# Three early loads issued by ScalarE instead of SyncE, and two warm-up matmuls fewer, in an audio tower kernel on eight cores

### Which function is being tuned?

```python
# x (128, 250, 256)
def tok(x, conv_w, conv_b, ln1_g, ln1_b, ln2_g, ln2_b):
    xp = x.reshape(B, T // 2, 2, C)                       # 125 tokens of 2 frames
    fused = jnp.einsum('btkc,ock->bto', xp, conv_w) + conv_b
    fused = _layernorm(fused, ln1_g, ln1_b)
    y = jax.nn.gelu(fused + jnp.mean(xp, axis=2), approximate=False)
    return _layernorm(y, ln2_g, ln2_b)

h = tok(x, ...)
h = h + attn(_layernorm(h), qk, ov)        # causal softmax(h qk h^T / 16) h ov
h = h + ffn(_layernorm(h), w_gate, w_up, w_down)
# ffn: activations quantised to 8 bits by row, weights to -1, 0, 1;
# down(silu(gate(x)) * up(x))
return h
```

### What does the change do?

ScalarE issues three loads, the first sequence of x, the bias and ln1, ahead of its first step. SyncE issues the others, with the order second half of the weights, second sequence, b1, and then as before. The warm-up has 9 matmuls in place of 11. No step of an engine's list is moved.

```diff
--- before.py
+++ after.py
@@ -40,7 +40,7 @@
 UT_BUFS = 3
 FFN_BUFS = 3
 RING = 4
-WARMUPS = 11
+WARMUPS = 9
 
 
 TENSOR_ORDER = """
@@ -131,8 +131,9 @@
                for step in TENSOR_ORDER.split() if "/" in step}
 ENGINE_OF = {step: name for name, steps in ORDERS.items() for step in steps}
 
-LOADS = ("conv_w0", "bias", "first_xT0", "conv_w1", "b1", "first_xT1", "ln1", "xT1", "xT2", "ln2", "qk", "ov",
+LOADS = ("conv_w0", "conv_w1", "first_xT1", "b1", "xT1", "xT2", "ln2", "qk", "ov",
          "xT3", "xT4", "w_raw0", "w_raw1", "w_raw2", "xT5", "xT6", "xT7")
+SCALAR_LOADS = ("first_xT0", "bias", "ln1")
 
 
 def seqs(p):
@@ -239,7 +240,7 @@
              "neg_max", "p_sum", "p_inv", "q_top", "q_inv", "q_scale", "step_gate", "step_up",
              "step_quant", "u_max", "u_top", "u_inv", "u_scale", "step_down"))
 
-        loaded = {name: sem(f"loaded_{name}") for name in LOADS}
+        loaded = {name: sem(f"loaded_{name}") for name in LOADS + SCALAR_LOADS}
         ones_filled = sem("ones_filled")
         filled = sem("filled")
         padded = sem("padded")
@@ -358,12 +359,8 @@
                     half = int(name[len("conv_w"):])
                     js = slice(half * (KC // 2), (half + 1) * (KC // 2))
                     sp.dma_start(conv_sb[:, js, :], conv_w[:, js, :]).then_inc(loaded[name], 16)
-                elif name == "bias":
-                    sp.dma_start(bias_c[:, :], bias).then_inc(loaded[name], 16)
                 elif name == "b1":
                     sp.dma_start(b1_cols[:, :], b1).then_inc(loaded[name], 16)
-                elif name == "ln1":
-                    sp.dma_start(vec[:, 0, :], ln1).then_inc(loaded[name], 16)
                 elif name == "ln2":
                     sp.dma_start(vec[:, 1:3, :].rearrange("p k c -> p (k c)"), ln2).then_inc(loaded[name], 16)
                 elif name == "qk":
@@ -379,9 +376,8 @@
                     sp.dma_start(xT[:, pair(p), :, :].rearrange("p n j t -> p (n j t)"),
                                  x_turned[p, :, :]).then_inc(loaded[name], 16)
                 else:
-                    n = int(name[len("first_xT"):])
-                    sp.dma_start(xT[:, n, :, :].rearrange("p j t -> p (j t)"),
-                                 x_turned[0, :, n * KC * T:(n + 1) * KC * T]).then_inc(loaded[name], 16)
+                    sp.dma_start(xT[:, 1, :, :].rearrange("p j t -> p (j t)"),
+                                 x_turned[0, :, KC * T:2 * KC * T]).then_inc(loaded[name], 16)
 
             def turn_q(p):
 
@@ -742,6 +738,10 @@
                      "copy_pT": copy_pT, "att_scale": att_scale, "q_int": q_int, "silu": silu, "u_int": u_int,
                      "copy_qT": copy_qT, "copy_uT": copy_uT,
                      "ffn_scale": ffn_scale}
+            act.dma_start(xT[:, 0, :, :].rearrange("p j t -> p (j t)"),
+                          x_turned[0, :, 0:KC * T]).then_inc(loaded["first_xT0"], 16)
+            act.dma_start(bias_c[:, :], bias).then_inc(loaded["bias"], 16)
+            act.dma_start(vec[:, 0, :], ln1).then_inc(loaded["ln1"], 16)
             for stage, n in ORDERS["scalar"]:
                 steps[stage](n)
```

### What did one profiled run look like?

One profiled execution on the slowest core, in us unless ns is written; L12 is line 12 of the kernel. 1 busy time (PEld: TensorE's weight loads), 2 busy tenths in 40 slices (PEclk: granted clock), 3 DMA queues, 4 the chain that ended last, 5 costly groups with the idle time before them and its releaser, 6 DMA issues.

```text
span 144.5 us, 3055 instructions; the slowest of 8 cores (143.5 to 144.5 us)
## 1 busy us (share of the span) xinstructions
PE 137.0 (95%) x872; PEld 112.2 (78%) x872; DVE 127.8 (88%) x345; ACT 107.5 (74%) x197; POOL 106.8 (74%) x197
## 2 busy tenths in 40 slices
PE   7599999799999999998999999999999999999991
PEld 7577767567689978997878787877977778778990
DVE  5235799999998996998999999999999999999981
ACT  3000815695857894699989999999999999998920
POOL 7008999354599917694865879958999999899560
PEclk9999999999999999999999999999999999999999
DMA  3899999960000000000000000123012304349345
GB/s 89 228 278 303 308 329 324 328 242 0 0 2 0 7 0 0 2 5 0 0 0 0 7 0 0 36 39 73 5 35 56 56 0 79 73 74 244 110 129 161
DMA packets 12729, 13.08 MB, mean 90 GB/s; under 512 B 9221, under 2 KB 9919, under 8 KB 12330
## 3 DMA queue, kind: packets, MB, share of 16 engines
q1 hardware_dynamic: 12662, 12.87, 31.5%
q10 hardware_dynamic: 52, 0.03, 0.1%
HBM read 8.75 MB, written 2.05 MB: 75 GB/s over the span
## 4 chain that ended last, share of the span: by engine, by line
PE 76%; DVE 12%; issue 4%; DMA 3%; ACT 2%; SPq 1%; DVEq 0%
PE ring L1153 18%; PE gate_ps L1285 10%; PE up_ps L1285 10%; PE ring L1306 10%; PE ring L1184 8%; DMA xT<-in_x_turned 3%; PE ring L1256 3%; PE ring L1276 3%; PE ring L1238 3%; PE ring L1156 3%; PE ring L1176 2%; DVE stats L837 2%; PE ring L1165 2%; PE ring L1248 1%; PE ring L1215 1%
## 5 line engine op out<-in xcount | busy, mean ns | idle before, releaser
L1153 PE MATMUL ring<-conv_sb,xT 128*125 128x256 f32 x128 | 31.4, 388 | 2.6 <-DMA xT<-in_x_turned 1.5
L1153 PEld LDWEIGHTS ring<-conv_sb,xT 128*125 128x125 f32 x128 | 22.7, 187 | 6.8 <-DMA xT<-in_x_turned 1.7
L1059 DVE TENSOR_TENSOR u<-u,up_ps 125x1024 f32<-125x1024 f32 x16 | 19.4, 1211 | 0.5 <-PE up_ps L1285 0.4
L1064 DVE TENSOR_REDUCE u_max<-u 125x1 f32<-125x1024 f32 x16 | 19.2, 1207 | 0.0
L479 POOL TENSOR_TENSOR rstd<-mv,neg_half 125x2 f32<-125x2 f32 x22 | 16.7, 763 | 2.5 <-DVE mv L844 2.4
L722 ACT ACTIVATE u<-gate_ps,step_gate 125x1024 f32<-125x1024 f32 x16 | 18.0, 1123 | 0.5 <-PE gate_ps L1285 0.3
L1285 PE MATMUL up_ps<-w_tern,qT 128*125 128x512 bf16 x64 | 16.5, 380 | 0.3 <-DVE qT L1046 0.3
L1285 PE MATMUL gate_ps<-w_tern,qT 128*125 128x512 bf16 x64 | 16.5, 380 | 0.0
L563 POOL TENSOR_SCALAR u<-u,u_scale 125x1024 f32<-125x1024 f32 x14 | 15.8, 1130 | 0.3 <-DVE u_scale L1079 0.3
L1306 PE MATMUL ring<-w_tern,uT 128*125 128x256 bf16 x128 | 16.0, 273 | 0.0
L1306 PEld LDWEIGHTS ring<-w_tern,uT 128*125 128x125 bf16 x128 | 14.2, 137 | 1.1
(11 more groups left out here) (150 smaller groups left out, 381.0 us busy)
## 6 DMA issues: line engine op xcount, KB each, us to landing
xT<-in_x_turned SPq DMA_DIRECT2D x7, 500.0 KB, 10.7
out_rows<-rows SPq DMA_DIRECT2D x7, 224.0 KB
w_raw<-in_w_gate SPq DMA_DIRECT2D x1, 1024.0 KB, 12.9
w_raw<-in_w_up SPq DMA_DIRECT2D x1, 1024.0 KB, 15.9
w_raw<-in_w_down SPq DMA_DIRECT2D x1, 1024.0 KB, 18.9
conv_sb<-in_conv_w SPq DMA_DIRECT2D x2, 256.0 KB, 4.2
xT<-in_x_turned SPq DMA_DIRECT2D x2, 250.0 KB, 5.0
vec<-in_ln SPq DMA_DIRECT2D x1, 256.0 KB, 8.2
```

Source lines behind the costliest of these rows:

```text
L1059: dve.tensor_tensor(u[0:T, i % U_BUFS, :], u[0:T, i % U_BUFS, :], up_ps[0:T, :], ALU.mult).then_inc(signal("times_up", i), 1)
L1064: dve.tensor_reduce(u_max[0:T, i:i + 1], u[0:T, i % U_BUFS, :], AX_X, ALU.max, apply_absolute_value=True).then_inc(signal("u_max", i), 1)
L1153: pe.matmul(dst, xT[:, PAIR * p + n, j, :], conv_sb[:, j, :], start=(j == 0), stop=False)
```

### How fast was the old version?

| what | before |
|---|---|
| time, median of 3 runs | 147.17 us (146.65 to 147.35) |
| the profiled execution's own time | 146.94 us |
| its span, first to last instruction | 144.5 us (cores 143.5 to 144.5) |
| TensorE busy | 137.0 us (95%) |
| VectorE busy | 127.8 us (88%) |
| ScalarE, GpSimd busy | 107.5 us (74%), 106.8 us (74%) |
| chain of waits by engine | PE 76%, DVE 12%, issue 4%, DMA 3% |
| the queue of the loads (q1) | 12.87 MB, 31.5% of 16 DMA engines |
| issue of the bias, the first sequence, ln1 on SyncE | 0.55, 0.57, 0.43 us |
| matmul records of the warm-up | 22, from 0.98 to 5.23 us |

### What happened to the run time?

The edit cost 1.3% of the run time.

The change made the kernel slower. It takes 149.25 us (median of 4 runs, 148.66 to 149.51) where the kernel before took 147.26 us (median of 4, 146.65 to 147.40). The ratio is 1.0131, with a 95% interval of 1.0092 to 1.017. The profiled execution took 149.34 us. The ratios of the experiments are against runs of the kernel before made beside them: median 147.09 us for the first four, 146.76 us for the last two. One run with the first sequence put back (150.38 us) and one with b1 alone moved (167.88 us) ran in a slower state and are left out of the ratios.

The account below looks back on a forecast made before the run. TensorE was taken to bound the kernel. 1.2 us off the first convolution's start, minus 0.3 us lost near 27 us, gave 0.9 to 1.0 us and a forecast of 146.2 us, range 145.4 to 147.3 us.

Parts of the forecast that it names:

- The first sequence is issued at 0.75 us: At the start, ScalarE can issue this load near 0.75 us, where SyncE issued it third at 1.80 us.
- The rival that put the table load first: Table load ahead of ScalarE's issues, first sequence issued at about 2.0 us, time near 147.9 us; chance of slower 0.09.
- With the same time to land: First sequence lands 4.93 us after issue, so the first convolution starts at 5.7 us, 1.05 us earlier; 1.2 us taken.
- The warm-up matmuls lie off the path: Before TensorE's first convolution, the two matmuls are worth 0.4 to 0.8 us of a stretch ending before the data arrives.
- the way to a slower time: Table load ahead of ScalarE's issues, or shorter warm-up leaving TensorE at its lower clock: near 147.9 us; chance of slower 0.09.
- What the start gains or loses arrives at the end: First convolution's start shift mostly reaches the end, if VectorE and GpSimd move with it; 1.2 us off the start.
- this wait growing: TensorE's gap near 27 us may grow by what GpSimd does not gain; 0.3 us lost there.
- GpSimd's first load lands 0.8 us earlier: Second pair, landing at 11.16 us, is issued about 1.5 us earlier; GpSimd gains perhaps 0.8 us.

Follow-up runs that it names:

- the first four: Changed kernel with: first sequence back on SyncE, 150.16 us; all loads on SyncE, 147.41 us; warm-up 11, 149.01 us; warm-up 27, 148.72 us.
- the last two: The kernel before with 9 warm-up matmuls in place of 11, 148.38 us; the kernel before with only b1 issued by ScalarE, 147.72 us.
- the three other kernels with 192 KB or more on the second queue: Changed kernel with the first sequence back on SyncE, 150.16 us; with warm-up 11, 149.01 us; with warm-up 27, 148.72 us.

### Why was the prediction wrong?

**The main cause.** Putting the first sequence (250 KB), the bias (64 KB) and ln1 (128 KB) on a second DMA queue beside the weights made the data for the first convolution later on at least half of the cores in the profiled executions, and the slowest core sets the time. With these loads moved and the warm-up left at 11 the kernel took 149.01 us, 1.0131 of the kernel before; that is the ratio of the whole change (1.0131, 149.25 us). With all loads back in SyncE's queue, in nearly the same order and the warm-up at 9, it took 147.41 us (1.002), with all first convolutions starting by 6.75 us instead of up to 8.81 us. A late start then costs twice: it came 2.03 us later on the slowest core of the changed kernel than on the slowest before, and the first convolution took 1.57 us longer, at the lower clock after a wait of 3.62 us.

**"The first sequence is issued at 0.75 us": right.** ScalarE issued it at 0.73 us, and its function table was loaded behind the three issues, at 2.35 us. The rival that put the table load first did not occur.

**"With the same time to land", 4.93 us: the step that failed.** On the slowest core it landed 8.03 us after its issue, and TensorE began at 8.81 us, not at 5.6 us. The 4.93 us had been taken as a property of the load, but it was measured with a single queue, where the first half of the weights landed at about 4.1 us, the first sequence at 6.73 and the second half at about 7.4. With two queues the first half of the weights, the first sequence and the second half of the weights all landed between 8.5 and 9.3 us on that core, whichever was issued first.

**Nor was it only the queue of this load.** With the bias and ln1 alone on ScalarE's queue, and the first sequence second in SyncE's, the kernel was no faster (150.16 us, ratio 1.0194, interval 1.0118 to 1.027), and the sequence took 7.42 us to land on the slowest core. The Trainium skill, page "DMA: Bandwidth & Descriptors", section "Issuing engines are not separate DMA queues", says that transfers from any issuing engine run on the same 16 DMA engines and interleave, so that issuing from several engines saves only the issuing time. The trace agrees as far as that goes: 1.07 us of issuing was saved. That the landing got 3.1 us longer is this case's measurement.

**The cores of a pair share less evenly.** Between 2 and 5 us the two cores of each neighbouring pair moved 1.25 to 1.29 MB together, hardly more than the 1.07 to 1.20 MB before, but one of them 0.84 to 0.88 MB and the other 0.38 to 0.44 (before, 0.61 to 0.65 and 0.44 to 0.55). The smaller share went to the core whose packets began later, in all four pairs before and after, and again in all four pairs of each of the three other kernels with 192 KB or more on the second queue. With one kilobyte there the shares were 0.49 to 0.60 MB, and the kernel lost 0.5%. The share alone does not make the load late: a core with 0.44 MB began its first convolution at 6.50 us in the kernel before, and another with 0.44 MB at 6.50 us with all loads in one queue, but at 7.95 us in the changed kernel, where 1.16 MB had come in by then against 0.86 and 0.97. How much of the delay is the smaller share and how much the other queue's bytes wasn't separated. The Trainium skill, page "HBM Reference", section "Specifications (TRN2)", says that the two cores of a domain share its memory bandwidth; the pairing in the trace agrees with it, one strong and one weak core in every pair. Why two queues make the sharing so uneven stays open: no kernel was tried in which one core of a pair has two queues and the other one.

**"The warm-up matmuls lie off the path": wrong.** Taking two of them away, with nothing else changed, cost 1.0% (148.38 us, interval 1.006 to 1.0138). They are not there for their result: the last matmuls of the warm-up of 11 run at twice the pace of the first (in the kernel before, 5 records from 1 to 2 us and 10 from 4 to 5 us on core 0). With 9 matmuls it stayed on the slow pace to the end on several cores (18 records in 4.21 us), and on one of them the first convolution then took 3.77 us instead of 1.99 us, after a wait of only 1.33 us. On three others of the same execution, with the same 4.21 us, it took 1.99 us after waits of 0.61 to 1.53 us, so what decides between them stays open, and so does whether the clock is all of the 1.0%. The prediction had named the shorter warm-up as part of the way to a slower time, 147.9 us, and gave all slower times together a chance of 0.09, which was too little. The two losses do not seem to add: 1.3% for the loads, 1.0% for the warm-up, 1.3% for both, though the intervals (0.6 to 2.0, 0.6 to 1.4, 0.9 to 1.7) are too wide to settle it. One reason can be seen: a core that waits long for its data can end at the lower clock with either warm-up (granted 0.50 after a wait of 3.62 us in the changed kernel, and after 2.36 us with 11 matmuls). The Trainium skill, page "TensorE: Matmul & The Clock Gate", section "What's actually happening", says that the clock gate has two states set by how busy TensorE has lately been, and that the point of change varies between runs; the 1.99 and 3.77 us on cores of one execution agree with two states, and show that the cores of one execution differ too.

**"What the start gains or loses arrives at the end": mostly right.** On the slowest core the second sequence's convolution began 3.67 us later (12.68 against 9.01 us): 2.03 us by the late start, 1.57 us by the clock. The span grew by 2.8 us (147.3 against 144.5). About 1.1 us was absorbed near 27 us, where TensorE had waited 1.06 us for VectorE and now waits for nothing. The prediction had this wait growing.

**"GpSimd's first load lands 0.8 us earlier": wrong.** It landed later, so that GpSimd began at 12.08 us on the slowest core instead of 11.16 us. Its load, the second pair, was issued earlier and landed later, as the others did.

### What carries over to other kernels?

A measured time from issue to landing holds for the queue order in which it was measured. In this kernel the transfers that decide when the first matmul starts did better in one queue, in the order in which they are wanted: a second queue issued the first sequence 1.07 us earlier, put other transfers beside it, and it landed later on the cores that set the time. Look at all cores before and after: here the best one gained 0.6 us (142.9 against 143.5) while the slowest lost 2.8. A warm-up that ends before the data comes is not free to be cut for that reason: look at how long the first real matmuls take on every core, and at more than one execution.

### What was not expected of the hardware?

- With 192 KB or more on a second queue, one core of every neighbouring pair moved 1.5 to 2.3 times what the other did between 2 and 5 us; with one queue, or 1 KB on the second, 1.0 to 1.6 times. The two ranges touch, so a single pair does not tell the kernels apart.
- The core that began later also got through fewer packets once it was under way: from 2 to 5 us there were 194 packets on core 0 against 504 on core 1, with the DMA engines busy most of the time on both.
- The granted clock in the profile's rows was 1.00 in stretches where eight matmul records took 3.77 to 3.78 us, as long as at 0.50. Near the start of an execution the lengths of the records tell more than the clock column.
